# Attention stage of a four-part token kernel: the values are copied out of PSUM by VectorE instead of ScalarE, and the per-group lists of VectorE, ScalarE, GpSimd and SyncE stand in a new order

## The chip, the cores and the metric

The kernel runs on one core of one Trainium2 chip. The metric is the device time of one execution in microseconds (us), lower is better. The engines are named as in the profile: PE is TensorE (PEld its weight loads), DVE is VectorE, ACT is ScalarE, POOL is GpSimd, SP is SyncE, which here only issues DMAs. "Idle before" an instruction is the time for which its engine had nothing running.

## What is computed

Four layers run one after the other on 128 x 128 tokens of 128 features, each with a layer norm ahead of it and a residual sum behind it. The change is in the first one, graph attention:

```python
Wh = einsum('bnf,fo->bno', h, W)             # h = layernorm(x); Wh are the values
s1, s2 = Wh @ a1, Wh @ a2
e = s1[:, :, None] + s2[:, None, :]
e = where(e >= 0, e, 0.2 * e)
e = where(adj == 0, -inf, e)
x = x + einsum('bij,bjo->bio', softmax(e), Wh)
# then: x = x + moe(layernorm(x)), 16 experts, each token goes to its top 2
#       x = x + graph_conv(layernorm(x)), x = x + binary_ffn(layernorm(x))
```

The same stage already does the first half of the second layer: it norms its own result, computes the logits of 16 experts, picks the top two of each token, counts each token's place among its expert's rows, and scatters the normed tokens to those rows in HBM.

## The kernel before

The stage works on 32 groups of 4 batches, a tile of 128 partitions x 512 (four 128 x 128 blocks). Each engine has a list of steps with a lag each, and `steps` unrolls it: in turn i an engine runs its steps in the order in which the list has them, a step of lag k for group i - k. So group t passes through the turns t to t + 9, and every engine works on some ten groups in one turn. Nothing reorders an engine's instructions: one that waits holds up all that stand behind it. Between engines there are counting semaphores, `wait_done` (the step that makes my input has done group t) and `wait_free` (the one that reads my buffer is done with the group that was in it).

The steps of a group, with the lines of the profile of before:

- SP: `load_a` (L414) loads x for the first norm, `load_d` (L419) loads it again for the residual sum, `store` (L424) writes the result. `load_d` and `load_a` each have four buffers.
- DVE: `stats_a` (L528) and `moments` (L161) for the first norm; after POOL's root, `shift` (L500) and `keep_tail` (L506); `leaky` (L534), `row_max` (L539), `negate` (L544) on the scores; `inverse_sum` (L548); `add_d` (L558), which reads the attention's result from PSUM; `stats_of` (L150) and again `moments` (L161) for the second norm; `logits` (L564), `top_values` (L573), `top_experts` (L582), `onehots` (L595), `pick_rank` (L601), `sum_rank` (L606), `keep_top` (L589) and `index` (L612 to L614) for the routing.
- POOL: `root` (L448 adds epsilon, L449 raises to the power of -0.5; for the first norm of group i and the second of group i - 5 in one go), `scatter` (L480, four indirect DMAs for a group), `scattered` (waits for a scatter's landing), and for 8 turns `split_weights` (L441), which subtracts the high parts of the expert weights from the weights.
- ACT: `norm_a` (L631) and `norm_d` (L679) apply the two norms, `exp_c` (L664) is the softmax's exponential, and five copies of 128 x 512 out of PSUM: `xnT_a` (L644), `wh_b` (L650, the values), `raw` (L656, the scores into `lk`), `attT_d` (L672), `xnT_d` (L687). `split_weights` (L638) makes the weights' high parts.
- PE: `tr_a` (L702) transposes, `wh_b` (L710 the values, L714 to L717 the scores), `att_c` (L725), `av_d` (L734), `tr_e` (L742), `gate_e` (L750), `rank` (L758 to L771).

The values' buffer `wh` holds four groups. PE's `wh_b` waits until the values of the group before have been copied out of bank 1; PE's `av_d` reads the copy two turns later.

The second norm is tied in a ring: `moments` of turn i (DVE) lets POOL take `root` of turn i, after POOL's scatter of that turn; DVE's `shift` of turn i + 1 waits for the root; and POOL's scatter of turn i + 1 waits for DVE's `index` of turn i.

Of the kernel before, what the change touches and what calls it, by code (L numbers as in the profile page):

```python
# [17 lines left out]
NG = BATCH // G  # L18
# [147 lines left out]
def build(nc, xt, adj, adjT, W, WT, a12, gate_w, w12, w3, w1l, w1n, w2l, w2n, b1, b2, rows, wgt, projT, out):  # L166
# [29 lines left out]
    with ctx:  # L196
# [208 lines left out]
        with nc.Block() as block:  # L405
            @block.sync
            def _(sp):
                for r in range(8):
                    sp.sem_inc(x1_st[r], 16)

                def load_a(q, r):
                    wait_free(sp, a_xn, at8(q, r), 4)
                    alone(sp, ticks["sync"])
                    sp.dma_start(xa[:, r % 4, :], xt_v[:, bass.ds(at8(q, r) * GW, GW)]).then_inc(xa_in[r], 16)  # L414

                def load_d(q, r):
                    wait_free(sp, a_avu, at8(q, r), 4)
                    alone(sp, ticks["sync"])
                    sp.dma_start(xd[:, r % 4, :], xt_v[:, bass.ds(at8(q, r) * GW, GW)]).then_inc(xd_in[r], 16)  # L419

                def store(q, r):
                    wait_done(sp, a_avu, at8(q, r))
                    alone(sp, ticks["sync"])
                    sp.dma_start(x1_d[:, bass.ds(at8(q, r) * GW, GW)], xo[:, r, :]).then_inc(x1_st[r], 16)  # L424

                steps(sp, [(1, load_a), (14, store), (2, load_d)], NG, ring=8, turns=4)
                for r in range(8):
                    sp.wait_ge(x1_st[r], 16 * (NG // 8 + 1))

            @block.gpsimd  # L430
            def _(pool):
# [54 lines left out]

                steps(pool, [(9, scatter), (6, split_weights, 0, 8), (0, root_a, 0, DL), (0, root_both, DL, NG), (11, scattered), (0, root_d, NG, NG + DL)], NG, ring=8, turns=4)

            @block.vector
            def _(dve):  # L490

                v = nc.vector
                for s in (a_st, a_stats, a_nb, a_lk, a_rm, a_max, a_inv, a_avu, a_st2, a_x1, a_tail, a_lg, a_top, a_kept, a_idx, a_oh,
                          a_pick, a_sum, a_ix):
# [27 lines left out]
                def stats_a(q, r):  # L522
# [4 lines left out]
                    for j in range(G):  # L527
                        last = v.bn_stats(stats[:, j, :], xa[:, r % 4, cols(j)])  # L528
                    last.then_inc(a_st, 1)

                def leaky(q, r):
# [83 lines left out]

                steps(dve, [(5, add_d), (0, stats_a), (1, shift_d, NG, NG + DL), (8, logits), (5, stats_of(nc, vt, xo, a_avu, stats2, a_x1, a_st2, ring=8)), (1, shift_both, DL, NG), (8, top_values), (3, leaky), (1, shift_a, 0, DL), (8, top_experts), (3, row_max), (8, onehots), (0, moments(nc, vt, stats, a_st, mv_a, a_stats, ring=8)), (3, negate), (5, moments(nc, vt, stats2, a_st2, mv_d, a_x1, ring=8)), (8, pick_rank), (8, sum_rank), (8, keep_top), (4, inverse_sum), (8, index)], NG, ring=8, turns=4)

            @block.scalar
            def _(act):
                s_ = nc.scalar  # L620
                for s in (a_xn, a_xnT, a_whs, a_raw, a_attT, a_exp, a_xn2, a_xn2T):
                    act.sem_inc(s, CREDIT)
# [17 lines left out]
                def xnT_a(q, r):  # L640
# [3 lines left out]
                    s_.activation(xnT[:, r % 2, :], psum[0][:, :], ACT.Copy).then_inc(a_xnT, 1)  # L644

                def wh_b(q, r):
                    t = at8(q, r)
                    wait_done(act, a_wh, t)
                    wait_free(act, a_av, t, 4)
                    s_.activation(wh[:, r % 4, :], psum[1][:, :], ACT.Copy).then_inc(a_whs, 1)  # L650

# [36 lines left out]

                steps(act, [(3, raw), (4, attT_d), (6, norm_d), (2, wh_b), (1, norm_a), (3, exp_c), (5, split_weights, 0, 8), (1, xnT_a), (6, xnT_d)], NG, ring=8, turns=4)

# [1147 lines left out]
```

## Time and profile before

| | us |
|---|---|
| median of 3 runs | 1453.05 |
| lowest and highest of them | 1451.1, 1457.04 |
| the profiled execution | 1447.37 |
| its span | 1445.6 |
| the attention stage in it | to about 325 |
| busy in the span: PE, DVE, ACT, POOL | 1062.6, 906.0, 812.0, 883.7 |

The profiled execution is one of its own; its span is the time from its first instruction to its last. Busy times overlap. The stage changed here ends with POOL's last scatter; a barrier of all engines follows, so all that comes later starts from there, and a shift of this end is a shift of the whole. Start times in the rows are microseconds from the span's start. An instruction's duration includes the time in which its successor on the same engine already runs, so what one costs its engine is the distance from its start to the start of the next.

### The profile page before, as it was taken

The numbers are of one execution on the slowest core, as the hardware profiler recorded it, in microseconds if no ns is written. First come the engines' busy times: TensorE is split into PE (matmuls) and PEld (weight loads), VectorE is DVE, ScalarE is ACT, GpSimd is POOL, SyncE is SP. The second block draws the span as 40 slices with busy tenths as digits, with TensorE's granted clock in tenths as the row PEclk, the third lists the DMA queues.
The fourth block names the chain that finished last, engine by engine and source line by source line (L and its number), as shares of the span: only waits on it lengthen the run. The fifth ranks groups of instructions, "written<-read, shape, count | busy, mean of one in ns | idle before, by whom it ended". The sixth has DMA issues, their size and how long they took to land. (4 is left out here: it accounts for less than half of the span.)

```text
span 1445.6 us, 33299 instructions
## 1 busy us (share of the span) xinstructions
PE 1062.6 (74%) x7597; PEld 894.5 (62%) x7598; DVE 906.0 (63%) x4088; ACT 812.0 (56%) x2068; POOL 883.7 (61%) x962
## 2 busy tenths in 40 slices
PE   0788999832988888999999829999999934644100
PEld 0567888731877777888888727777777823543100
DVE  3599999833866566677777737899797730012222
ACT  0798999811445444655555427888788613544100
POOL 1378888862776666066666667677775660057776
PEclk9998999855999999999999959999999755555555
DMA  4323444415676666555555245444441106879643
GB/s 181 126 77 118 156 146 153 147 49 146 178 204 187 179 184 193 172 183 178 182 181 156 67 144 148 151 124 127 123 133 53 46 27 110 154 152 218 171 126 115
DMA packets 232368, 204.80 MB, mean 142 GB/s; under 512 B 93348, under 2 KB 174248, under 8 KB 231976
## 3 DMA queue, kind: packets, MB, share of 16 engines
q1 hardware_dynamic: 173576, 144.45, 34.5%
q0 software_dynamic: 25088, 44.09, 10.2%
q10 hardware_dynamic: 33568, 14.68, 4.4%
q8 instruction: 57, 0.93, 0.3%
q14 instruction: 79, 0.65, 0.1%
HBM read 89.74 MB, written 104.99 MB: 135 GB/s over the span
## 5 line engine op out<-in xcount | busy, mean ns | idle before, releaser
L944 POOL DMA_INDIRECT y_d<-yo,y_row x144 | 137.8, 957 | 121.4 <-DVE y_row L1111 52.1
L1697 POOL DMA_INDIRECT ye<-yb_d,slot x128 | 125.9, 983 | 125.1 <-DMA yb_d<-yb_s 86.4
L1018 PEld LDWEIGHTS bank<-w_s,hidT 128*128 128x128 f32 x1152 | 148.9, 192 | 41.0 <-issue 32.2
L1018 PE MATMUL bank<-w_s,hidT 128*128 x1152 | 156.3, 279 | 17.3 <-issue 12.0
L928 POOL DMA_INDIRECT xe_d<-x1s,ix x128 | 130.2, 1017 | 57.2 <-issue 29.8
L1314 POOL DMA_INDIRECT sorted_d<-sx,slot x128 | 124.5, 973 | 62.0 <-issue 34.8
L1762 DVE TENSOR_TENSOR oe<-ye,rows_b 128x512 f32<-128x512 bf16 x32 | 22.3, 697 | 216.7 <-DMA ye<-yb_d,slot 216.7
L1049 ACT ACTIVATE gate<-bank 128x256 f32<-128x256 f32 x288 | 94.7, 380 | 103.2 <-PE bank L998 76.0
L1307 POOL DMA_INDIRECT yg<-y_d,slot x128 | 123.6, 965 | 45.6 <-issue 36.3
L480 POOL DMA_INDIRECT xe_d<-xn,ix x128 | 128.2, 1002 | 36.6 <-issue 27.7
L1092 DVE COPY hidT<-bank 128x512 f32<-128x512 f32 x144 | 99.5, 691 | 77.3 <-PE bank L1007 71.4
L1716 PE MATMUL bank<-signs,xsT 128*64 x512 | 73.5, 309 | 98.2 <-DMA xsT<-sorted_d 66.4
L1042 ACT ACTIVATE xT_hi<-bank 128x256 fp32r<-128x256 f32 x144 | 55.3, 384 | 136.6 <-PE bank L977 97.2
L1716 PEld LDWEIGHTS bank<-signs,xsT 128*64 128x64 bf16 x512 | 64.0, 127 | 107.6 <-issue 104.1
L1735 ACT ACTIVATE yb_s<-bank 64x512 bf16<-64x512 f32 x128 | 68.6, 584 | 105.7 <-PE bank L1716 103.0
L996 PE MATMUL bank<-w_lo,xT_hi 128*128 x288 | 127.1, 441 | 0.0
L998 PE MATMUL bank<-w_hi,xT_hi 128*128 x288 | 114.5, 398 | 0.0
L997 PE MATMUL bank<-w_hi,xT_lo 128*128 x288 | 113.7, 395 | 0.0
L1085 DVE TENSOR_TENSOR hid<-gate,bank 128x256 f32<-128x256 f32 x288 | 106.9, 412 | 2.1 <-ACT gate L1049 2.1
L1007 PE MATMUL bank<-ident,hid 128*128 128x128 f32 x576 | 86.4, 273 | 0.2 <-issue 0.2
L1077 DVE TENSOR_TENSOR xT_lo<-bank,xT_hi 128x256 fp32r<-128x256 f32 x144 | 60.0, 417 | 31.0 <-ACT xT_hi L1042 30.9
L1118 DVE SCALAR_TENSOR_TENSOR yo<-bank,xg 128x128 f32<-128x128 f32 x144 | 43.9, 346 | 46.9 <-PE bank L1018 46.3
(258 smaller groups left out, 2973.1 us busy)
## 6 DMA issues: line engine op xcount, KB each, us to landing
xg<-xe_d SPq DMA_DIRECT2D x288, 66.0 KB
y_d<-yo SPq DMA_DIRECT2D x72, 128.0 KB
sorted_d<-zeros SPq DMA_DIRECT2D x32, 288.0 KB
xa<-in_xt_dram SPq DMA_DIRECT2D x32, 256.0 KB
xd<-in_xt_dram SPq DMA_DIRECT2D x32, 256.0 KB
x_d<-xo SPq DMA_DIRECT2D x32, 256.0 KB
x1s<-x_d SPq DMA_DIRECT2D x32, 256.0 KB
sgn_d<-sg SPq DMA_DIRECT2D x32, 256.0 KB
```

What stands on the lines that cost most here:

```text
L480: pool.indirect_dma_start(xe_d, bass.IndirectOffsetOnAxis(ap=ix1[:, r, j:j + 1], axis=0), xn2[:, r, j, :], None).then_inc(a_sc[r], 16)
L928: pool.indirect_dma_start(xe_d, bass.IndirectOffsetOnAxis(ap=ix2[:, r, j:j + 1], axis=0), x1s[:, r, j, :], None).then_inc(x1_sc[r], 16)
L944: pool.indirect_dma_start(y2_d, bass.IndirectOffsetOnAxis(ap=y_row[:, r, k:k + 1], axis=0), yo[:, r, k, :], None).then_inc(y2_sc[r], 16)
L996: mm(bh[r % 2][k][:, :], xT_hi[:, r % 4, k, :], w_lo, start=True, stop=False)
L997: mm(bh[r % 2][k][:, :], xT_lo[:, r % 4, k, :], w_hi, start=False, stop=False)
L998: last = mm(bh[r % 2][k][:, :], xT_hi[:, r % 4, k, :], w_hi, start=False, stop=True)
L1018: last = mm(by[:, k * P:(k + 1) * P], hidT[:, r % 4, k, c * P:(c + 1) * P], w3_s[:, bass.ds(experts[k], 1), c, :].rearrange("p a c -> p (a ...
L1085: last = v.tensor_tensor(hid[:, r % 4, k, :], gate[:, r % 2, k, :], bh[r % 2][k][:, HID:2 * HID], ALU.mult)
L1307: pool.indirect_dma_start(yg[:, t % 8, j, :], None, y_d, bass.IndirectOffsetOnAxis(ap=slot[:, 0, t * G + j:t * G + j + 1], axis=0)).then_i ...
L1314: pool.indirect_dma_start(sorted_d, bass.IndirectOffsetOnAxis(ap=slot1[:, t * G + j:t * G + j + 1], axis=0), sx[:, t % 8, j, :].bitcast(BF ...
L1697: pool.indirect_dma_start(ye[:, t % 8, j, :], None, yb_d, bass.IndirectOffsetOnAxis(ap=slot1[:, t * G + j:t * G + j + 1], axis=0)).then_in ...
L1716: last = mm(psum[r % 2 * BANKS + h][0:PB, k * P:(k + 1) * P], xsT[:, r, b * PB:(b + 1) * PB], signs[:, bass.ds(pats[b], 1), :].rearrange(" ...
```

## The change

The copy of the values (`wh_b` of ACT, an `activation` with Copy) becomes `keep_wh` of DVE, a `tensor_copy` from the same bank to the same buffer, with the same waits, at the same lag 2. DVE's, ACT's, POOL's and SP's lists get a new order; `load_d` has lag 6 in place of 2, `scattered` 12 in place of 11. PE's list is as it was.

```diff
-                steps(sp, [(1, load_a), (14, store), (2, load_d)], NG, ring=8, turns=4)
+                steps(sp, [(1, load_a), (14, store), (6, load_d)], NG, ring=8, turns=4)
...
-                steps(pool, [(9, scatter), (6, split_weights, 0, 8), (0, root_a, 0, DL), (0, root_both, DL, NG), (11, scattered), (0, root_d, NG, NG + DL)], NG, ring=8, turns=4)
+                steps(pool, [(9, scatter), (0, root_d, NG, NG + DL), (6, split_weights, 0, 8), (0, root_a, 0, DL), (0, root_both, DL, NG), (12, scattered)], NG, ring=8, turns=4)
...
+                def keep_wh(q, r):
+                    t = at8(q, r)
+                    wait_done(dve, a_wh, t)
+                    wait_free(dve, a_av, t, 4)
+                    v.tensor_copy(wh[:, r % 4, :], psum[1][:, :]).then_inc(a_whs, 1)
...
-                def wh_b(q, r):
-                    t = at8(q, r)
-                    wait_done(act, a_wh, t)
-                    wait_free(act, a_av, t, 4)
-                    s_.activation(wh[:, r % 4, :], psum[1][:, :], ACT.Copy).then_inc(a_whs, 1)
...
-                steps(act, [(3, raw), (4, attT_d), (6, norm_d), (2, wh_b), (1, norm_a), (3, exp_c), (5, split_weights, 0, 8), (1, xnT_a), (6, xnT_d)], NG, ring=8, turns=4)
+                steps(act, [(3, raw), (1, norm_a), (4, attT_d), (6, norm_d), (3, exp_c), (1, xnT_a), (5, split_weights, 0, 8), (6, xnT_d)], NG, ring=8, turns=4)
```

DVE in one turn of the stage's middle, from `add_d` on, before (`wh` are the values, `lk` the scores, `rn` root and shift of the norms, `mv` moments, `xo` the result):

```order
L558 SCALAR_TENSOR_TENSOR xo<-bank,rsum,xd 128x128 x4
L528 BN_STATS stats<-xa 128x6 x4
L564 TENSOR_TENSOR lg<-bank,rows_b 128x64
L150 BN_STATS stats<-xo 128x6 x4
L500 SCALAR_TENSOR_TENSOR rn<-mv,rn 128x8
L506 COPY tail<-rn 128x4x2
L573 MAX top<-lg 128x8 x4
L534 SCALAR_TENSOR_TENSOR lk<-lk 128x512
```

The same stretch of a turn in the changed kernel, where each line number behind `keep_wh` is 6 higher:

```order
L528 BN_STATS stats<-xa 128x6 x4
L570 TENSOR_TENSOR lg<-bank,rows_b 128x64
L564 SCALAR_TENSOR_TENSOR xo<-bank,rsum,xd 128x128 x4
L500 SCALAR_TENSOR_TENSOR rn<-mv,rn 128x8
L506 COPY tail<-rn 128x4x2
L579 MAX top<-lg 128x8 x4
L150 BN_STATS stats<-xo 128x6 x4
L161 BN_AGGR mv<-stats 128x2 x4
L540 SCALAR_TENSOR_TENSOR lk<-lk 128x512
```

`shift` (L500) now stands ahead of the statistics of the result (L150), directly behind `add_d`, and the turn begins with the statistics of x. The end of the same turn on DVE, before:

```order
L161 BN_AGGR mv<-stats 128x2 x4
L601 TENSOR_TENSOR picked<-oh,bank 128x128
L606 TENSOR_REDUCE pick<-picked 128x8
L589 COPY top<-top 128x8
L548 RECIPROCAL rsum<-rsum 128x4
L612 CAST slot<-pick 128x4
L613 TENSOR_SCALAR slot<-pick 128x4
L614 CAST ix<-pick 128x4
```

And in the changed kernel:

```order
L161 BN_AGGR mv<-stats 128x2 x4
L535 COPY wh<-bank 128x512
L607 TENSOR_TENSOR picked<-oh,bank 128x128
L554 RECIPROCAL rsum<-rsum 128x4
L612 TENSOR_REDUCE pick<-picked 128x8
L595 COPY top<-top 128x8
L618 CAST slot<-pick 128x4
L619 TENSOR_SCALAR slot<-pick 128x4
L620 CAST ix<-pick 128x4
```

The copy of the values stands behind the moments of the second norm, and the reciprocal has moved between the two steps of the rank. ACT in turn 6, from `raw` on, before and, in the second piece, in the changed kernel (`xn<-xa` is the first norm, `xn<-xo` the second):

```order
L656 ACTIVATE lk<-bank 128x512
L672 ACTIVATE attT<-bank 128x512
L679 ACTIVATE xn<-xo,rn 128x128 x4
L650 ACTIVATE wh<-bank 128x512
L631 ACTIVATE xn<-xa,rn 128x128 x4
L664 ACTIVATE att,rsum<-lk,rmax 128x128 x4
L638 ACTIVATE w_hi<-w_lo 128x1024
L644 ACTIVATE xnT<-bank 128x512
```

```order
L656 ACTIVATE lk<-bank 128x512
L637 ACTIVATE xn<-xa,rn 128x128 x4
L672 ACTIVATE attT<-bank 128x512
L679 ACTIVATE xn<-xo,rn 128x128 x4
L664 ACTIVATE att,rsum<-lk,rmax 128x128 x4
L650 ACTIVATE xnT<-bank 128x512
L644 ACTIVATE w_hi<-w_lo 128x1024
```

The first norm has moved ahead of the copy of the attention, the copy of the values is gone, and the transposed input of the next product (`xnT`) stands ahead of the weights' high part.

## Rows read from the trace of the kernel before

**Rows 1.** The page, its first line: the span.

```profile
span 1445.6 us, 33299 instructions
```

**Rows 2.** Two stretches: length, busy PE, PEld, DVE, ACT, POOL; granted clock, DMA share, GB/s.

```profile
88.00:136.00 48.00, 40.50 (x288) 34.48 (x289) 46.29 (x237) 42.30 (x116) 41.74 (x37) 0.89 0.31 95
136.00:262.00 126.00, 119.02 (x967) 101.75 (x965) 121.82 (x813) 124.17 (x366) 104.62 (x105) 1.00 0.47 150
```

**Rows 3.** Timeline of POOL, one turn: start, duration, engine, line, operation, [idle before].

```profile
206.18 0.26 POOL L448 TENSOR_SCALAR rn<-mv 128x8 f32<-128x8 f32 x1
206.52 1.67 POOL L449 TENSOR_TENSOR rn<-rn,mhalf 128x8 f32<-128x8 f32 x1
...
212.31 0.96 POOL L480 DMA_INDIRECT xe_d<-xn,ix  x1 [0.30 <-ACT xn L631]
213.30 0.26 POOL L448 TENSOR_SCALAR rn<-mv 128x8 f32<-128x8 f32 x1
```

**Rows 4.** Timeline of POOL: first indirect DMA of turns 9, 14, 32; the last one.

```profile
88.52 1.23 POOL L480 DMA_INDIRECT xe_d<-xn,ix  x1 [0.20 <-issue]
...
135.91 1.10 POOL L480 DMA_INDIRECT xe_d<-xn,ix  x1 [0.19 <-issue]
...
265.58 1.10 POOL L480 DMA_INDIRECT xe_d<-xn,ix  x1 [0.20 <-issue]
...
318.00 0.95 POOL L480 DMA_INDIRECT xe_d<-xn,ix  x1 [0.30 <-issue]
```

**Rows 5.** Timeline of DVE: start of turn 14; turn 23, from `add_d` to `add_d`.

```profile
133.98 1.11 DVE L558 SCALAR_TENSOR_TENSOR xo<-bank,rsum,xd 128x128 f32<-128x128 f32 x4
...
198.41 1.13 DVE L558 SCALAR_TENSOR_TENSOR xo<-bank,rsum,xd 128x128 f32<-128x128 f32 x4
...
204.54 0.29 DVE L601 TENSOR_TENSOR picked<-oh,bank 128x128 f32<-128x128 bf16 x1
204.86 0.28 DVE L606 TENSOR_REDUCE pick<-picked 128x8 f32<-128x128 f32 x1
...
205.45 1.13 DVE L558 SCALAR_TENSOR_TENSOR xo<-bank,rsum,xd 128x128 f32<-128x128 f32 x4
...
208.23 0.17 DVE L500 SCALAR_TENSOR_TENSOR rn<-mv,rn 128x8 f32<-128x8 f32 x1
```

**Rows 6.** Timeline of ACT, the copy of the values and what follows it.

```profile
209.99 0.57 ACT L650 ACTIVATE wh<-bank 128x512 f32<-128x512 f32 x1
210.47 1.63 ACT L631 ACTIVATE xn<-xa,rn 128x128 f32<-128x128 f32 x4
```

**Rows 7.** Timeline of DVE in the expert stage: a copy of 128 x 512 from PSUM.

```profile
400.98 0.69 DVE L1092 COPY hidT<-bank 128x512 f32<-128x512 f32 x1 [0.46 <-issue]
401.59 0.74 DVE L1085 TENSOR_TENSOR hid<-gate,bank 128x256 f32<-128x256 f32 x2
```

**Rows 8.** Groups of DVE instructions, 142 to 256 us: busy, mean ns | idle before.

```profile
L558 DVE SCALAR_TENSOR_TENSOR xo<-bank,rsum,xd 128x128 f32<-128x128 f32 x63 | 17.8, 342 | 0.9 <-DMA x_d<-xo 0.9
```

**Rows 9.** Timeline of DVE in the fill: the leaky step of group 1.

```profile
52.58 0.69 DVE L534 SCALAR_TENSOR_TENSOR lk<-lk 128x512 f32<-128x512 f32 x1 [2.68 <-ACT lk L656]
```

**Rows 10.** Timeline of POOL from turn 5: root, then the first split of weights.

```profile
61.14 0.24 POOL L448 TENSOR_SCALAR rn<-mv 128x8 f32<-128x8 f32 x1 [5.29 <-DVE mv L161]
...
63.84 2.37 POOL L441 TENSOR_TENSOR w_lo<-w_lo,w_hi 128x1024 fp32r<-128x1024 f32 x1 [0.71 <-ACT w_hi L638]
```

**Rows 11.** Timeline of DVE: the shift of turn 6.

```profile
64.24 1.99 DVE L500 SCALAR_TENSOR_TENSOR rn<-mv,rn 128x8 f32<-128x8 f32 x1
```

**Rows 12.** Timeline of DVE in turn 11: `keep_top`.

```profile
112.27 2.61 DVE L589 COPY top<-top 128x8 f32<-128x8 f32 x1
```

**Rows 13.** Timeline of POOL in turn 11: the split of weights.

```profile
112.46 2.38 POOL L441 TENSOR_TENSOR w_lo<-w_lo,w_hi 128x1024 fp32r<-128x1024 f32 x1
```

**Rows 14.** Timeline of DVE in turn 8: first step of `index`.

```profile
86.73 0.15 DVE L612 CAST slot<-pick 128x4 int32<-128x4 f32 x1
```

**Rows 15.** Timeline of POOL in turn 8: the power.

```profile
86.65 1.67 POOL L449 TENSOR_TENSOR rn<-rn,mhalf 128x8 f32<-128x8 f32 x1
```

More of the change, by code:

```diff
@@ L492, in _ @@
                 v = nc.vector
-                for s in (a_st, a_stats, a_nb, a_lk, a_rm, a_max, a_inv, a_avu, a_st2, a_x1, a_tail, a_lg, a_top, a_kept, a_idx, a_oh,
+                for s in (a_whs, a_st, a_stats, a_nb, a_lk, a_rm, a_max, a_inv, a_avu, a_st2, a_x1, a_tail, a_lg, a_top, a_kept, a_idx, a_oh,
                           a_pick, a_sum, a_ix):
@@ L614, in index @@
                     v.tensor_copy(ix1[:, r, :], pick[:, :, 0]).then_inc(a_ix, 1)
-                steps(dve, [(5, add_d), (0, stats_a), (1, shift_d, NG, NG + DL), (8, logits), (5, stats_of(nc, vt, xo, a_avu, stats2, a_x1, a_st2, ring=8)), (1, shift_both, DL, NG), (8, top_values), (3, leaky), (1, shift_a, 0, DL), (8, top_experts), (3, row_max), (8, onehots), (0, moments(nc, vt, stats, a_st, mv_a, a_stats, ring=8)), (3, negate), (5, moments(nc, vt, stats2, a_st2, mv_d, a_x1, ring=8)), (8, pick_rank), (8, sum_rank), (8, keep_top), (4, inverse_sum), (8, index)], NG, ring=8, turns=4)
+                steps(dve, [(0, stats_a), (8, logits), (5, add_d), (1, shift_both, DL, NG), (1, shift_a, 0, DL), (8, top_values), (5, stats_of(nc, vt, xo, a_avu, stats2, a_x1, a_st2, ring=8)), (0, moments(nc, vt, stats, a_st, mv_a, a_stats, ring=8)), (1, shift_d, NG, NG + DL), (3, leaky), (8, top_experts), (3, row_max), (8, onehots), (3, negate), (5, moments(nc, vt, stats2, a_st2, mv_d, a_x1, ring=8)), (2, keep_wh), (8, pick_rank), (4, inverse_sum), (8, sum_rank), (8, keep_top), (8, index)], NG, ring=8, turns=4)
             @block.scalar
@@ L620, in _ @@
                 s_ = nc.scalar
-                for s in (a_xn, a_xnT, a_whs, a_raw, a_attT, a_exp, a_xn2, a_xn2T):
+                for s in (a_xn, a_xnT, a_raw, a_attT, a_exp, a_xn2, a_xn2T):
                     act.sem_inc(s, CREDIT)
```

## Prediction

> **What bounds the kernel now.** I read the span first [rows 1], then the busy times by stretch, then one turn of the middle engine by engine. The change touches only the stage that ends with POOL's last scatter [rows 4]; behind it stands a barrier, so I look for what moves that end. From 136 to 262 us four engines look full: PE 119, DVE 122, ACT 124 of 126 us [rows 2], POOL 105, and by busy time POOL is the idlest. The timeline says the opposite: POOL's turn goes power, four indirect DMAs with a gap of 0.30 before each that no other engine ends, root again, from 206.18 to 213.30, which is 7.12 [rows 3]. The shift on DVE begins at 208.23, just behind the power's end at 206.52 + 1.67 = 208.19: there DVE waits for POOL [rows 3, 5]. In the turn ahead of it DVE needs 7.04 from `add_d` to `add_d` [rows 5]. So POOL sets the pace at 7.12, and DVE has 0.08 to spare. With the split of weights (2.38 us [rows 13]) the turn of POOL is 7.12 + 2.33 = 9.45; from 88.52 to 135.91 five turns take 47.4 [rows 4], 9.48 each. The 18 turns from there to 265.58 take 129.7, 7.2 each. Behind that POOL goes on alone to 318.00.
>
> **What the change removes and adds, in the middle of the stage.** On ACT the copy of the values goes: 209.99 to 210.47, 0.48 a turn [rows 6]. ACT falls from about 7.0 to 6.5 a turn. While POOL or DVE sets the pace that is worth nothing.
>
> On DVE the same copy comes. The trace has it only from another bank, in the expert stage: 128 x 512 of float32 from PSUM, whose successor starts 401.59 - 400.98 = 0.61 later [rows 7]. I take 0.61. From below ACT's 0.48 bounds it [rows 6], from above the full duration, 0.69 [rows 7]. The new order gives a little back: from the product with the ranks to its sum DVE spends 204.86 - 204.54 = 0.32 on an instruction of 0.29 [rows 5], since the sum waits for it, and the reciprocal, 0.09 of DVE, now runs inside that distance; against it the first step of `index` has lost the reciprocal ahead of it and waits for the sum some 0.05. DVE's turn becomes 7.04 + 0.61 - 0.09 + 0.02 = **7.58**, between 7.4 and 7.7.
>
> That is more than POOL's 7.12, so DVE takes over the pace. POOL's root of a turn waits for the second moments, which end 6.1 into DVE's turn (the statistics of x, logits, `add_d`, shift and so on, by their distances in the turn of rows 5); root, power and issue take 0.34 + 1.67 + 0.19, so POOL's next scatter starts 0.8 into DVE's next turn, is through at 5.9, and POOL idles the rest. The shift's place is 0.78 + 0.12 + 1.04 = 1.94 into the turn, 1.2 behind the power's end: it no longer waits.
>
> The 18 turns cost 18 x 7.58 = 136.4. At their start POOL's scatter stands 135.91 - 133.98 = 1.9 behind DVE's turn [rows 4, 5], at their end 0.8; POOL eats this lead before it must wait. So POOL needs 136.4 - 1.1 = 135.3 where it needed 129.7: **+5.6**. By the bounds of the turn it is +2.5 to +8. Copying off DVE's end of the list delays nobody else: PE's next product into bank 1 comes about 2 us after the copy's end, and PE's `av_d` reads it a turn later.
>
> **The fill.** Here ACT and PE set the pace at first. DVE's leaky step of group 1 starts at 52.58, behind an idle time of 2.68 that ACT's copy of the scores ends [rows 9]. ACT then waits for neither the product of the values nor its copy ahead of `norm_a`; walked through, `exp_c` of group 0 comes 1.3 earlier and that leaky step at about 51.4, 1.1 earlier. In turn 5 the statistics of x stand ahead of `add_d` instead of between it and the second moments, 0.8 more; the root of turn 5 [rows 10] moves from 61.14 to about 59.1.
>
> In turns 6 to 8 POOL's split of weights stands behind the root. Split and DVE's shift collide: the split starts at 63.84, the shift at 64.24 and lasts 1.99 where its like takes 0.17 [rows 5, 10, 11], to the end of the split; from there to the next root are 2.5 us. In the new order shift has its place 0.9 earlier in the turn and the split comes later on ACT's list, so the shift gets in first, and it is the leaky step, which also reads two tiles of SBUF, that is held to the end of the split. Behind that stand only `row_max`, `negate` and the moments, 1.7 us to the root in turns 6 and 7. The three turns that took 25.2 take about 22.7 by that walk. Together the first scatter comes 4.6 earlier. The walk leaves out some fifteen hand-overs of 0.04, as 208.19 to 208.23 above [rows 3, 5], so I take **-4**, with 0 (the lock only changes its victim) and -6 as ends.
>
> Turns 9 to 13 stay at POOL's 9.45: `keep_top` runs into the split as before (2.61 for a copy of 8 columns, to the split's end [rows 12, 13]), and DVE's 0.5 more disappears in that wait. If the split were not there, these five turns would cost 2.3 more.
>
> **SP, POOL's list and the end of the stage.** `load_d` waits for `add_d` of four groups before; at lag 2 it held back the load of x and the store behind it in SP's list until one turn before use, at lag 6 both go three turns ahead. DVE lost 0.9 to such stores in 16 turns [rows 8]; the gain lies inside turns counted above. The first loads no longer share the rings with xd, but PE's first product sets the pace there, so nothing. `scattered` a turn later frees the rows of `xn2` a turn later, still two turns ahead of need. In turns 32 to 40 DVE has less to do than POOL, and the sequence of POOL's work is the same: 318.00 moves with turn 32.
>
> **The sum.** -4 + 5.6 = +1.6: 1447.37 + 1.6 = 1449.0 for an execution like the profiled one (span 1447.4). The median of the runs shown is 5.7 above the profiled execution, so the forecast is **1454.7**.
>
> **A rule weighed against this.** From 0.08 to 0.37 us into the power POOL and DVE work side by side: the power starts at 86.65, the cast of `index` at 86.73 and takes its usual 0.15 [rows 14, 15], the two steps behind it too. Under the split a copy of 8 columns is held for its whole length [rows 12, 13]. The Trainium skill ("SBUF — State Buffer", section "Who interferes with whom") has one rule for both: a VectorE copy within SBUF and a GpSimd instruction use one shared pair of ports, and whoever has it keeps it for the whole instruction. The split agrees; the power, in its first third, does not.
>
> **The rivals.**
> *The power holds `keep_top`* (slower). In the new rhythm the power runs from 6.5 to 8.2 of DVE's turn, and `keep_top` and `index`, which before stood beside indirect DMAs, come at 7.3 to 7.5, in its middle, of which no row tells. Held to 8.2, DVE's turn ends at 8.5, and the ring holds itself there: 18 x 8.5 - 1.8 = 151.2, +21.5, with the fill +17.5, **1470.6**. It decides as soon as DVE and not POOL sets the pace. Against it stand rows 14 and 15. 0.10.
> *The clock falls.* PE's granted clock is 1.00 in the middle and 0.89 where PE waits for more than 1 us in a turn [rows 2]. PE would now wait 0.5 a turn. With dips as in the split turns PE's 7.0 of work become about 8; +8 to +15. 0.06.
> *The fill gains nothing*: +5.6, **1458.7**. 0.12.
> *POOL keeps the pace*, because the copy fits into waits of DVE that I don't see: 18 x 7.12 = 128.2, -1.5, with the fill -5.5, **1447.6**. DVE's 122 of 126 [rows 2] speaks against it. POOL's work is the floor, so much more than -7.5 can't be had. 0.08.
>
> **How the numbers follow.** The forecast's case has 0.64, from 1451 to 1461. 0.5% is 7.3 us, about what a measurement of this kernel can tell from no change. Faster by more needs the last rival and the best fill: 0.07. Slower by more: the first two, and 0.04 from a turn near 7.7 with a poor fill: 0.20. The rest, 0.73, is within. The range of 1447.5 to 1466 leaves out the first rival, part of the second and a sliver below.
>
> **What would show it.** In the profile of the changed kernel: `keep_wh` at 0.69 and 0.61 to its successor; DVE's turn from 136 to 270 at 7.58 with hardly an idle time; POOL idle 0.4 a turn ahead of root, behind moments; first scatter at 84.5; turn 32's scatter at 267.3 plus or minus 3; last scatter near 320; ACT idle about 0.5 to 1 a turn. `keep_top` lasting 0.16 there refutes the first rival, about 1.0 confirms it. I am wrong if POOL still goes at 7.12, if the first scatter is not ahead of 88.5, or if the clock in the middle is under 1.00.

## The result: 0.6% slower, 1462 us, and the profile after

The kernel with the copy of the values on DVE and the new lists takes **1461.98 us** (median of 4 runs, 1460.75 to 1462.96); the kernel before, timed beside it, 1452.07 (1451.07 to 1457.04). The ratio of the two, with its 95% interval, is **1.0061 [1.0035, 1.0086]** (the quotient of the two medians is 1.0068). The forecast of 1454.7 was 7.3 too low; the time lies in the range, and in the case "slower by over 0.5%", which had 0.20, not in the one that had 0.73.

The profiled execution has a span of 1460.6 us. The middle of the stage and the split turns, by stretch (columns as in [rows 2]):

```profile
core 0: us, PE busy (x) PEld busy (x) DVE busy (x) ACT busy (x) POOL busy (x), PEclk, DMA share, GB/s
88.00:136.00 48.00, 38.73 (x287) 31.78 (x286) 47.08 (x243) 39.38 (x108) 41.95 (x36) 0.96 0.34 106
156.00:270.00 114.00, 103.68 (x837) 86.99 (x837) 111.61 (x710) 104.00 (x303) 94.71 (x90) 1.00 0.47 147
```

DVE is busy for 98% of the middle, ACT for 91% where it was 99%, and the granted clock is 1.00. One turn of DVE, from the copy to where its next turn's statistics begin, shows no idle time (timeline: start, duration, engine, line, operation):

```profile
209.03 0.65 DVE L535 COPY wh<-bank 128x512 f32<-128x512 f32 x1
209.61 0.27 DVE L607 TENSOR_TENSOR picked<-oh,bank 128x128 f32<-128x128 bf16 x1
...
210.12 0.16 DVE L595 COPY top<-top 128x8 f32<-128x8 f32 x1
...
210.38 0.16 DVE L620 CAST ix<-pick 128x4 int32<-128x4 f32 x1
210.45 0.86 DVE L528 BATCH_NORM_STATS2 stats<-xa 128x6 f32<-128x128 f32 x4
```

The copy costs 209.61 - 209.03 = 0.58 here. A little earlier in the same turn stands the leaky step:

```profile
206.72 0.66 DVE L540 SCALAR_TENSOR_TENSOR lk<-lk 128x512 f32<-128x512 f32 x1
...
208.46 0.28 DVE L601 TENSOR_TENSOR oh<-count,idx 128x128 bf16<-128x128 f32 x1
```

POOL in the same place, to be set against [rows 3]:

```profile
204.31 1.10 POOL L480 DMA_INDIRECT xe_d<-xn,ix  x1 [0.19 <-issue]
...
206.97 1.23 POOL L480 DMA_INDIRECT xe_d<-xn,ix  x1 [0.30 <-issue]
208.51 1.09 POOL L480 DMA_INDIRECT xe_d<-xn,ix  x1 [0.30 <-issue]
209.63 0.26 POOL L448 TENSOR_SCALAR rn<-mv 128x8 f32<-128x8 f32 x1
209.97 1.68 POOL L449 TENSOR_TENSOR rn<-rn,mhalf 128x8 f32<-128x8 f32 x1
211.84 1.10 POOL L480 DMA_INDIRECT xe_d<-xn,ix  x1 [0.19 <-issue]
```

From scatter to scatter 211.84 - 204.31 = 7.53. POOL does not idle ahead of its root, as the forecast had it: the last indirect DMA ends at 208.51 + 1.09 = 209.60 and the root starts at 209.63. In place of an idle time its third and fourth indirect DMAs last 1.23 and 1.09 where before has 0.96 [rows 3]: one starts while DVE's leaky step runs (206.72 to 207.38), the other while `onehots` does. DVE waits for nobody in that turn. The power runs from 209.97 to 211.65, and `keep_top` (L595, 210.12) stands in the middle of it with its 0.16. The first scatters of turns 9, 14 and 32, and the last one, as in [rows 4]:

```profile
87.17 1.23 POOL L480 DMA_INDIRECT xe_d<-xn,ix  x1 [0.20 <-issue]
...
135.27 1.10 POOL L480 DMA_INDIRECT xe_d<-xn,ix  x1 [0.19 <-issue]
...
272.38 1.10 POOL L480 DMA_INDIRECT xe_d<-xn,ix  x1 [0.19 <-issue]
...
325.67 0.96 POOL L480 DMA_INDIRECT xe_d<-xn,ix  x1 [0.30 <-issue]
```

The stage ends 7.7 later than in the first profile of before (318.00). The first scatter gained 1.3 (88.52 to 87.17) and not 4, and the 18 turns took 137.1 in place of 129.7.

### The profile page after: what moved, and what is told of

Read it like the earlier page. It is cut to its first block and busy times, and to the rows that moved or that the text cites. A ratio compares the mean times of both kernels' runs of the same rounds, so it can differ in the third digit from the quotient of the medians.

```text
span 1460.6 us, 33299 instructions
## 1 busy us (share of the span) xinstructions
PE 1064.5 (73%) x7597; PEld 893.6 (61%) x7598; DVE 922.1 (63%) x4120; ACT 803.3 (55%) x2036; POOL 889.1 (61%) x962
## 5 line engine op out<-in xcount | busy, mean ns | idle before, releaser
L1018 PE MATMUL bank<-w_s,hidT 128*128 x1152 | 156.2, 279 | 17.9 <-issue 12.9
L480 POOL DMA_INDIRECT xe_d<-xn,ix x128 | 134.9, 1054 | 37.9 <-issue 29.8
L1007 PE MATMUL bank<-ident,hid 128*128 128x128 f32 x576 | 86.8, 273 | 0.0
```

The costliest lines, as they stand in the source:

```text
L480: pool.indirect_dma_start(xe_d, bass.IndirectOffsetOnAxis(ap=ix1[:, r, j:j + 1], axis=0), xn2[:, r, j, :], None).then_inc(a_sc[r], 16)
L1018: last = mm(by[:, k * P:(k + 1) * P], hidT[:, r % 4, k, c * P:(c + 1) * P], w3_s[:, bass.ds(experts[k], 1), c, :].rearrange("p a c -> p (a ...
```

## The experiments

Twelve kernels, in three groups of four; the kernels of a group ran on one chip with the kernel before beside them. All ratios are to that. The times "S9", "S14", "S32" and "last" are the starts of POOL's first scatter of turns 9, 14 and 32 and of its last one, "x" is the start of DVE's first statistics of x, in us of each kernel's own trace.

| kernel | median | ratio [95%] | x | S9 | S14 | S32 | last |
|---|---|---|---|---|---|---|---|
| before, first profile | 1452.07 | | 25.0 | 88.5 | 135.9 | 265.6 | 318.0 |
| before_again | 1457.00 | 1.0012 [0.9997, 1.0028] | 25.1 | 89.3 | 136.8 | 267.7 | 320.0 |
| after | 1461.98 | 1.0061 [1.0035, 1.0086] | 32.3 | 87.2 | 135.3 | 272.4 | 325.7 |
| after_again | 1464.40 | 1.0062 [1.0044, 1.0080] | 32.1 | 88.0 | 136.1 | 271.7 | 325.0 |
| copy_only | 1468.64 | 1.0075 [1.0046, 1.0103] | 32.2 | 90.5 | 138.5 | 276.5 | 329.2 |
| orders_only | 1456.32 | 1.0001 [0.9983, 1.0019] | 25.2 | 85.7 | 133.4 | 266.9 | 320.0 |
| half_copy | 1459.93 | 1.0030 [1.0009, 1.0051] | 32.0 | 86.8 | 134.6 | 268.0 | 321.1 |
| first_loads_after | 1458.34 | 1.0024 [1.0007, 1.0041] | 24.9 | 83.1 | 131.2 | 267.8 | 321.1 |
| first_loads_before | 1456.92 | 1.0013 [0.9995, 1.0031] | 24.7 | 90.5 | 138.0 | 269.1 | 321.5 |
| after_one_more | 1461.50 | 1.0046 [1.0029, 1.0063] | 25.1 | 84.5 | 132.6 | 268.2 | 321.5 |
| before_one_less | 1459.13 | 1.0028 [1.0013, 1.0043] | 32.1 | 92.2 | 139.6 | 269.3 | 321.7 |
| split_on_dve | 1448.65 | 0.9943 [0.9926, 0.9959] | 25.2 | 88.8 | 129.5 | 260.5 | 312.8 |
| split_late | 1445.05 | 0.9924 [0.9908, 0.9941] | 25.2 | 84.9 | 121.2 | 250.9 | 309.2 |
| after_split_late | 1456.76 | 1.0007 [0.9991, 1.0022] | 32.3 | 84.5 | 122.5 | 258.8 | 317.1 |

### Which half of the change costs

**copy_only** is before with `keep_wh` on DVE behind the second moments, every other list as it was.

```diff
-steps(act, [(3, raw), (4, attT_d), (6, norm_d), (2, wh_b), (1, norm_a), ...
+steps(act, [(3, raw), (4, attT_d), (6, norm_d), (1, norm_a), ...
-steps(dve, [..., (5, moments of xo), (8, pick_rank), ...
+steps(dve, [..., (5, moments of xo), (2, keep_wh), (8, pick_rank), ...
```

> The kernel before with the copy of the values alone moved to DVE (behind the second moments in DVE's list), all lists otherwise in their old order. Theory A (DVE's 0.6 us a turn is the cost): DVE's turn in the middle of the stage goes from 7.12 to 7.65, without the 0.1 that the new order gives back; POOL's last scatter comes 6 to 9 us later than before; the time is 6 to 9 us above before. Theory B (the new order of the lists is what costs, the copy hides): the time is within 2 us of before and DVE's turn stays at 7.12.

Measured: a turn of 7.57 in the middle, S9 90.5, last 329.2, ratio 1.0075. So the copy costs without the new lists too, and more than was expected: the last scatter comes 11.2 and 9.2 later than in the two profiles of before, and the medians differ by 12.9 (1468.64 and 1455.70). Part of it is not the copy: x comes late, at 32.2. Against before_one_less, a kernel further down that has x as late (32.1) and the copy on ACT, the last scatter is 7.5 later (329.2 and 321.7), within the 6 to 9; 1.3 of that is one turn behind the split that takes 8.44 there and 7.13 in before_one_less, of which more below.

**orders_only** is after with the copy back on ACT, behind `norm_d`.

```diff
-steps(act, [(3, raw), (1, norm_a), (4, attT_d), (6, norm_d), (3, exp_c), ...
+steps(act, [(3, raw), (1, norm_a), (4, attT_d), (6, norm_d), (2, wh_b), (3, exp_c), ...
```

> The kernel before with the new lists of DVE, ACT, POOL and SP, but the copy of the values still on ACT, behind norm_d. Theory A: POOL keeps the pace at 7.12, DVE's turn has 0.1 to spare, and the fill is a little shorter; the time is 0 to 4 us below before. Theory B (the order costs): 5 us or more above before, with turns of 7.4 or more.

Measured: ratio 1.0001; S9 85.7, 3 earlier than before, but a turn of 7.27 where before has 7.12, which neither theory had. The view of waits from 156 to 262 us (engine, what it was about to do <- for whom: us in total, times, longest) shows a wait of DVE:

```profile
PE bank L766 <- DVE oh L595: 6.0, 14, 0.7
...
DVE picked L601 <- PE bank L771: 2.9, 14, 0.2
```

DVE makes `onehots`, PE counts with it, and DVE's `pick_rank` waits 0.2 in each of 14 turns. In both kernels 0.86 lie between the starts of the two steps; in the old list the moments of x fill them, in the new one they stand elsewhere. DVE's turn without this wait is 7.06, as before (7.04), so the new lists give DVE no time back here. So even without the copy the new lists make DVE's turn longer than POOL's.

**half_copy** is after with only 256 of the 512 columns copied; half of the values is left out, and the product reads the other half twice.

```diff
-v.tensor_copy(wh[:, r % 4, :], psum[1][:, :])
+v.tensor_copy(wh[:, r % 4, 0:256], psum[1][:, 0:256])
```

> The changed kernel with only the first 256 of the 512 columns of the values copied, and the product with the attention reading these two blocks twice, so that half of the values is left out. Theory A: DVE's turn is 7.53 - 0.27 = 7.26, and the time falls by 4 to 5 us against the changed kernel. Theory B (DVE is not what sets the pace in the changed kernel): the turn stays at 7.53.

Measured: a turn of 7.28 (7.26 expected), ratio 1.0030. So the pace of the changed kernel does follow DVE's copy. Against no copy (7.27) half a copy costs nothing: `keep_wh` stands just ahead of `pick_rank`, in DVE's wait for PE. Half of the copy fits into this wait, the other half does not: 7.53. With the old lists, the same whole copy takes the turn from 7.12 to 7.57. Both ways to the new kernel meet at about 7.55, which is what the forecast said by the copy alone.

### Why the fill gained 1.3 and not 4

From the root of turn 5 to that of turn 8 before takes 25.2, and the walk through the fill gave 22.7 for the new lists; after takes 22.0 (62.98 to 84.98). But all of it came late: the root of turn 5 stands at 62.98, not at 59.1. DVE's first statistics, on x, stand at 32.3 in after and at 25.0 in before. **first_loads_after** holds ACT's two loads of weights until SP has issued its first two loads of x:

```diff
+act.wait_ge(s_first, 2)          # SP raises it behind each of its first two loads of x
 act.dma_start(w12_s[:, :, :], w12).then_inc(s_w, 16)
```

> The changed kernel, with ACT's two loads of the expert weights (6 MB) held back until SP has issued its first two loads of x. In the profile of the changed kernel the weights were issued 0.03 us ahead of the first load of x and that load was seen at 32.3, against 25.0 before, where x came 0.04 us ahead. Theory C (which of the two is issued first decides the fill): the first statistics of x start near 25, the second ones by 36.6 or earlier, and POOL's first scatter comes about 3 us earlier than 87.2; the time falls by about 3 us. Theory D (the order of SP's loads, without xd between them, is what delayed it, or chance): the first statistics stay near 32 or move without the first scatter moving.

Measured: statistics at 24.9, S9 83.1, ratio 1.0024. That gives the 4 back. It also moves the loads by 1 us, so it does not tell whether their order or their start counts. **first_loads_before** does the same to before:

> The kernel before with ACT's weight loads held until SP has issued its first two loads of x; everything is computed. In the kernel after the same edit brought the first statistics from 32.3 to 24.9 and the first scatter from 87.2 to 83.1. Theory C: in the kernel before x is ahead of the weights already, so the first statistics stay at 25.0 and the second (36.6) come at 26.4, the first scatter comes at 88.5 or up to 1 earlier, since the first product and not x sets the pace of the fill there: time within 1.5 of before. Rival: the second load of x counts, which landed at 36.6: the first scatter 2 to 4 earlier and the time too.

Measured: x at 24.7 and 26.3 in place of 25.1 and 37.0, yet S9 90.5 and the ratio 1.0013. The second load of x came 11 us earlier and bought nothing; the third came at 44.0 in place of 42.6. **before_again** and **after_again**, unchanged kernels, asked whether the order is chance:

> The kernel before, unchanged, profiled once more, because behind the stage that was changed the profiled execution of the kernel after and of all four experiments so far stand 3 to 8 us further from the one of before than at the stage's own end. Theory 1: the profiled execution of before was itself a short one (1447.4, below all of its timed runs), and its later stages are what was short: the first scatter comes at 88.5 and the last at 318 again, within 0.5, but the last ye is stored at 1441 to 1445 in place of 1438.4. Theory 2: the later stages do depend on the change: everything comes within 1 us of the first profile of before, last ye at 1438.4. For the first loads: the first statistics of x stood at 25.0, with the load of x issued 0.04 ahead of the weights' loads; if the order of issue is fixed by the program it is 25.0 again, if it varies from execution to execution it can be 32.

> The kernel after, unchanged, profiled and timed on the same chip as the others of this group. Theory C (which of ACT's weight loads and SP's first load of x is issued first decides when x lands) was shown by holding the weights back; what is open is whether the order is the program's or chance. If the program's: first statistics of x at 32.3, first scatter 87.2, turn 32's scatter 272.4, last scatter 325.7 again, all within 0.5. If chance: they can be at 25, 83.5, 268.5 and 322. The turn of DVE in the middle is 7.53 in either case, and the turn with the fallen clock (9.3 between two scatters) comes again at the same place, turn 15 to 16, if it is the program's.

Measured: 25.1 and 32.1. It is the program's. The timeline of the first issues in before_again, with the first statistics of x:

```profile
21.82 0.82 SPq L414 DMA_DIRECT2D xa<-in_xt_dram  x2
21.86 0.41 ACTq L623 DMA_DIRECT2D w_lo<-in_w_dram  x1
...
25.08 0.87 DVE L528 BATCH_NORM_STATS2 stats<-xa 128x6 f32<-128x128 f32 x4 [1.44 <-DMA xa<-in_xt_dram]
```

The same of after_again:

```profile
21.67 0.41 ACTq L629 DMA_DIRECT2D w_lo<-in_w_dram  x1
21.70 0.82 SPq L414 DMA_DIRECT2D xa<-in_xt_dram  x2
...
32.06 0.87 DVE L528 BATCH_NORM_STATS2 stats<-xa 128x6 f32<-128x128 f32 x4 [8.44 <-DMA xa<-in_xt_dram]
```

The order turns over by 0.07 us, and from the issue of x to its statistics it is 3.3 us in the first and 10.4 in the second. What makes ACT earlier? The step that went from ACT took its line of preparation along: each engine raises the semaphores of its own steps once at the start, ACT eight of them ahead of its weight loads in before, seven in after. **after_one_more** adds one instruction to after, **before_one_less** moves one in before:

```diff
 # after_one_more, ACT's list in after
+act.sem_inc(s_more, CREDIT)      # nobody reads it
 act.dma_start(w12_s[:, :, :], w12)
 # before_one_less, ACT's list in before
-for s in (a_xn, a_xnT, a_whs, a_raw, ...):
+for s in (a_xn, a_xnT, a_raw, ...):
     act.sem_inc(s, CREDIT)
 act.dma_start(w12_s ...); act.dma_start(w3_s ...)
+act.sem_inc(a_whs, CREDIT)
```

> The kernel after, with one thing added: ACT raises one more semaphore, which nobody reads, ahead of its two weight loads. In all profiles of kernels whose copy is on ACT (before, before_again, orders_only, split_on_dve) the first load of x is issued 0.04 to 0.05 ahead of the weights' and the first statistics of x stand at 25.0 to 25.2; in all with the copy on DVE (after, after_again, copy_only, half_copy) the weights' loads are 0.02 to 0.03 ahead and the statistics stand at 32.0 to 32.3, whatever the lists of SP are. The copy on ACT brings with it one credit that ACT raises ahead of its loads, about 0.07 us. Theory D: this one instruction is the difference. Then the loads of the weights are issued 0.04 behind that of x, the first statistics come at 25, the first scatter at 83.5 to 84.5 in place of 87.2 to 88.0, the time is 3 to 4 below after. Rival: it is something else in ACT's program (its length, where its code lies): 32 and 87.5 again.

> The kernel before, with the credit for the copy of the values raised by ACT behind its two weight loads in place of ahead of them; nothing else. Theory D, the other way round: the weights' loads are issued 0.02 to 0.03 ahead of the first load of x, and the first statistics come at 32 in place of 25. In copy_only, whose lists are those of before, the first scatter then stood at 90.5 against 88.5 and 89.3: the time is 1 to 3 above before. Rival (something else in ACT's program): 25 and 89, time as before.

Measured: the one goes from 32.1 to 25.1 and from S9 88.0 to 84.5, the other from 25.1 to 32.1 and from 89.3 to 92.2. The first issues of after_one_more:

```profile
21.65 1.29 SPq L415 DMA_DIRECT2D xa<-in_xt_dram  x3
21.70 0.41 ACTq L631 DMA_DIRECT2D w_lo<-in_w_dram  x1
...
25.12 0.87 DVE L529 BATCH_NORM_STATS2 stats<-xa 128x6 f32<-128x128 f32 x4 [1.55 <-DMA xa<-in_xt_dram]
```

So the theory holds in both directions: one semaphore instruction of ACT is worth 3.5 us in after and 3 in before, at S9, where two profiles of one kernel differ by 0.8. In the medians after_one_more is at 1.0046 and after_again at 1.0062; these two intervals overlap, so the gain in time is seen in the traces and only probable in the medians. The new lists and the copy have thus moved S9 by -4.4 with x early (89.3 and 88.5, mean 88.9, to 84.5), as forecast, and lost 3.1 of it to a load that the diff does not name. The 84.5 is partly luck: the root of turn 5 is at 60.29 in after_one_more, 1.3 earlier than in before on the mean where the walk had 2.0, and the three turns behind it take 3.2 less where it had 2.5.

### Does POOL's split of weights hide DVE's longer turn?

**split_on_dve** is before with the subtraction (L441) on DVE, behind the reciprocal, at the same lag.

```diff
-steps(pool, [(9, scatter), (6, split_weights, 0, 8), (0, root_a, 0, DL), ...
+steps(pool, [(9, scatter), (0, root_a, 0, DL), ...
-steps(dve, [..., (4, inverse_sum), (8, index)], ...
+steps(dve, [..., (4, inverse_sum), (6, split_weights, 0, 8), (8, index)], ...
```

> The kernel before with the subtraction that splits the weights (turns 6 to 13) moved from POOL to DVE, behind the reciprocal; everything is computed. Theory of the prediction: POOL sets the pace of 9.45 in the turns with the split, 7.12 of its own and 2.33 for the subtraction; DVE's leaky step, two inputs of 512 columns, takes 0.68, so one of 1024 columns about 1.3, which makes DVE's turn 7.04 + 1.3 = 8.3 there and frees keep_top (2.4 held, 0.16 free). Five turns at 8.3 for 9.45 are -5.8, turns 6 to 8 give another 0 to -2: first scatter 86.5 to 88.5, the scatter of turn 14 at 128 to 130 in place of 135.9, last scatter 310 to 312, time 6 to 8 below before. Rival: PE, granted 0.82 to 0.89 in that stretch, and ACT set the pace once POOL is relieved: turn 8.8 to 9.2, gain 1.5 to 3. Second rival: PE's clock falls lower still since work and waits are packed otherwise: no gain.

Measured: turns 10 to 12 at 8.14 in place of 9.45 (turn 9 at 8.61, turn 13 at 7.71), ratio 0.9943. S14 is in the expected range (128 to 130), S9 and the last scatter are a little above theirs. The groups of DVE from 97.4 to 121.8 us (busy, mean ns):

```profile
L529 DVE TENSOR_TENSOR w_lo<-w_lo,w_hi 128x1024 fp32r<-128x1024 f32 x3 | 3.6, 1192 | 0.0
...
L589 DVE COPY top<-top 128x8 f32<-128x8 f32 x3 | 0.5, 160 | 0.0
```

The subtraction takes DVE 1.19 where it took POOL 2.38 [rows 13], and `keep_top` is back from 2.4 to 0.16. But POOL is not rid of it. Its timeline in the same place:

```profile
102.34 0.26 POOL L443 TENSOR_SCALAR rn<-mv 128x8 f32<-128x8 f32 x1
102.68 2.69 POOL L444 TENSOR_TENSOR rn<-rn,mhalf 128x8 f32<-128x8 f32 x1
105.57 1.10 POOL L475 DMA_INDIRECT xe_d<-xn,ix  x1 [0.20 <-issue]
```

The power takes 2.69 and not 1.67: it is stretched where DVE subtracts (102.64 to 103.83). POOL's turn is 7.12 + 1.02 = 8.14, DVE's 7.04 + 1.1 = 8.14; both fit.

**split_late** takes both halves of the split out of turns 5 to 13 and puts them into turns 33 to 41, where POOL's scatters alone set the pace. The end of the lists of ACT and DVE:

```diff
+steps(act, [..., (6, xnT_d), (9, split_weights, NG - 8, NG)], ...
+steps(dve, [..., (8, index), (10, split_weights, NG - 8, NG)], ...
```

> The kernel before, with both halves of the split of the weights (ACT's copy and the subtraction, this one on DVE) moved from turns 5 to 13 into turns 33 to 41, where POOL's scatters alone set the pace and DVE and ACT stand idle for 5 and more of every 15 us; everything is computed. split_on_dve gave 0.9943 of before, with 8.14 a turn in turns 9 to 13. Theory of the prediction (a turn costs what its slowest engine needs): turns 9 to 13 go at POOL's 7.12 in place of 9.45, 5 x 2.33 = -11.7, turns 6 to 8 at about 7.1 in place of 8.4 on the mean, -3 to -4, and the end of the stage stays as it is: last scatter 303 to 305, time 13 to 16 below before. Rival 1: the subtractions hold back POOL's descriptors at the end of the stage (DVE and POOL share a port), 8 x 1.2 = up to 10 lost again: -5. Rival 2: the loads of the weights still run until then and the clock stays low for longer: PE sets a pace of 8 in turns 9 to 13: -8 to -10.

Measured: **0.9924 [0.9908, 0.9941]**, 1445.05 us, the best of all. S9 is 4.4 earlier than in before_again, from S9 to S14 it takes 36.2 in place of 47.4, 7.24 a turn. Together that is 15.6, and the turns from S14 to S32 take another 1.2 less; before_again has a turn of 8.4 with a fallen clock there, the first profile of before has not and takes as long as split_late (129.7 and 129.8). The end of the stage gives 5.9 back: from S32 to the last scatter it takes 58.3 in place of 52.4. The timeline of POOL there, and of DVE beside it:

```profile
297.06 0.96 POOL L475 DMA_INDIRECT xe_d<-xn,ix  x1 [0.30 <-issue]
...
299.59 1.96 POOL L475 DMA_INDIRECT xe_d<-xn,ix  x1 [0.30 <-issue]
301.85 1.96 POOL L475 DMA_INDIRECT xe_d<-xn,ix  x1 [0.30 <-issue]
```

```profile
299.50 3.49 DVE L529 TENSOR_TENSOR w_lo<-w_lo,w_hi 128x1024 fp32r<-128x1024 f32 x3
```

An indirect DMA of POOL takes 1.96 and not 0.96 where it starts beside DVE's subtraction of two tiles of SBUF. That is the first rival in its expectation, at 6 of its "up to 10". The move took a cost off one busy stretch and onto the engine that is critical in the next.

**after_split_late** is the same edit in after.

> The kernel after with the same edit as split_late; everything is computed. The prediction held that turns 9 to 13 hide DVE's longer turn behind POOL's 9.45 and that without the split they would show it. If so, turns 9 to 32 all go at DVE's 7.53 here and at 7.12 in split_late: 23 x 0.41 = 9.4, of which the new lists give back what they give in the fill (-3 to +2): this kernel 7 to 12 above split_late, where after is 7 to 9 above before. Rival: DVE's 7.53 in the middle is itself a consequence of the turns before it (a rhythm that sets in behind the split), then both go at 7.1 to 7.3 and the two differ by under 4.

Measured: turns 10 to 14 take 7.52 or 7.53 each, as in the middle; S9 to S32 takes 174.3, in split_late 166.0, difference 8.3; the medians differ by 11.7. So with the split gone from there, the copy on DVE costs in the split turns as well, and the forecast's step on them (0.5 more of DVE disappears behind the split) is borne out from the other side: S9 to S14 is 48.1 against 47.4 in the kernels with the split, 38.0 against 36.2 in those without, so the split hid 1.1 of 1.8.

## Why the prediction was right in its mechanism and wrong in its size

Set against both profiles of each kernel (after and after_again, before and before_again), by the terms of its sum:

| term | forecast | measured |
|---|---|---|
| first scatter | -4 (0 to -6) | 87.6 - 88.9 = -1.3 |
| turns 9 to 14 | 0 | 48.1 - 47.4 = +0.7 |
| turns 14 to 32 | +5.6 (+2.5 to +8) | 136.4 - 130.3 = +6.1 |
| turn 32 to the last scatter | 0 | 53.3 - 52.4 = +0.9 |
| end of the stage | +1.6 | +6.3 |
| time | +1.6 | +9.9 and +9.4 |

The miss at the stage's end is mostly the first term. With x early, in after_one_more, the stage ends at 321.5, against 319.0 for before (mean of two): +2.5, near the forecast's 1.6. The late load of x brings 3.5 more (after_again, 325.0). In the medians this is less clear: after_one_more is still at 1.0046. How the 2.5 divide between lists and copy isn't settled by orders_only, which ends at 320.0: it has one of the turns with a fallen clock (8.6, see below) and after_one_more has none.

**The turn of DVE: right.** 7.58 forecast, 7.53 found. `keep_wh` lasts 0.65 and costs 0.58, against 0.69 and 0.61 forecast from the expert stage [rows 7]. DVE took the pace over from POOL: it waits for nobody in the middle, and halving its copy shortens the turn by 0.25. Of the 0.07 that the new lists were to give back, 0.04 is seen between copy_only (7.57) and after (7.53). The 18 turns take 135.6 in after_again against 135.3 forecast; in after they take 137.1, since one of them has a fallen clock (below). POOL's lead gave back 0.6 of the 1.1 (in after_again turns 14 and 15 take 7.13 and 7.35), and four turns of 7.59 to 7.78 took 0.7.

**How POOL falls back to DVE's pace: wrong.** The forecast had POOL idle for 0.4 a turn ahead of its root, waiting for DVE's second moments. From 156 to 270 us POOL's root has 1.5 us of idle time in 15 turns. POOL is held earlier in the turn instead: its third indirect DMA starts beside the leaky step and its fourth beside `onehots`, 0.27 and 0.13 longer than the 0.96 of before, and 7.12 + 0.40 is 7.52. A POOL that runs ahead meets these steps of DVE and is pushed back, so that the pace is still DVE's. That this holds POOL back in place of the moments is read from the rows; no run took the collision away. Before has the same hold now and then: two of its 18 turns take 7.7, with a DMA of 1.48 and one of 1.42.

**The fill: the step "The first loads no longer share the rings with xd, but PE's first product sets the pace there, so nothing" failed.** x landed 7 us later, because ACT's weight loads went ahead of it by 0.03. The forecast looked at what SP's list does to x and not at what the removal does to the engine that issues the weights. With the order restored by one instruction, S9 is 84.5, the forecast's own number, by two misses of 0.7 that cancel. The lock did change its victim as the walk had it: the leaky step of turn 7 takes 1.85 and not 0.66 and is held by POOL's split, here in two rows of after (timeline):

```profile
72.57 2.35 POOL L441 TENSOR_TENSOR w_lo<-w_lo,w_hi 128x1024 fp32r<-128x1024 f32 x1 [0.59 <-ACT w_hi L644]
...
73.62 1.85 DVE L540 SCALAR_TENSOR_TENSOR lk<-lk 128x512 f32<-128x512 f32 x1
```

**Turns 9 to 13: nearly right.** `keep_top` is held as before, five times 2.10 in place of 2.37 on the mean; the pace stays at 9.45 but for the first of these turns, which takes 10.28 against 9.59. There, too, POOL's third indirect DMA starts beside the leaky step and takes 1.50.

```profile
L595 DVE COPY top<-top 128x8 f32<-128x8 f32 x5 | 10.5, 2099 | 0.0
```

**The end: 318.00 "moves with turn 32" failed by 0.9.** Turn 32 takes 7.19 in place of 6.49, since the second and third indirect DMAs take 1.52 and 1.09 beside the same two steps of DVE. Orders_only has the same 7.19 without the copy and copy_only 6.51 with it, so these 0.7 come with the new lists.

**Power holds `keep_top` (0.10): refuted.** `keep_top` lasts 0.16 in the middle of the power. The case that the forecast feared from the rule in the Trainium skill ("SBUF — State Buffer", section "Who interferes with whom": the engine that has the shared pair keeps it for the whole instruction) did not come in any turn from 156 to 270. But the power takes 2.69 in place of 1.67 beside DVE's subtraction of two tiles (above), which started 0.04 ahead of it, so the two do collide, at the power's start at least.

**The clock falls (0.06): not in the middle.** It is 1.00 from 156 to 270. It does fall in one place, behind the split, and did so in before_again as well. The stretches of after:

```profile
136.00:141.00 5.00, 3.02 (x25) 2.84 (x25) 5.00 (x35) 4.71 (x16) 3.98 (x6) 0.86 0.61 188
141.00:146.00 5.00, 5.00 (x22) 4.60 (x23) 4.86 (x33) 3.65 (x9) 4.20 (x4) 0.50 0.16 54
```

and of before_again:

```profile
136.00:141.00 5.00, 3.02 (x30) 2.55 (x28) 4.85 (x36) 3.29 (x9) 3.89 (x5) 0.99 0.58 190
141.00:146.00 5.00, 5.00 (x25) 5.00 (x26) 4.82 (x28) 4.27 (x14) 4.38 (x5) 0.50 0.43 129
```

In both, PE does 3.02 of work in 5 us and then has 5.00 of 5 at 0.50, which is 1.2 GHz. DVE waits for PE, and POOL's scatter for DVE's `ix`, here in after:

```profile
151.03 1.10 POOL L480 DMA_INDIRECT xe_d<-xn,ix  x1 [1.48 <-DVE ix L620]
```

The turn from 15 to 16 takes 8.6 in after and 7.35 in after_again, 8.4 in before_again and in first_loads_before, 8.4 to 8.6 in copy_only, orders_only and half_copy, 7.1 in before_one_less: up to 1.5 in an execution, and not an effect of the change. The first profile of before has none of it.

**The base.** The forecast added 1.6 to a profiled execution of 1447.37 and then the 5.7 by which the median was above it. That was the right way to do it: the first profile of before ends its stage 2 us ahead of before_again (318.0, 320.0) and needs 1127.6 from there to the end of the span, where before_again needs 1135.2 and after, after_again and after_one_more 1134.9, 1136.8 and 1134.5. Read against that one profile, the later stages would seem to have lost 7 us; they have lost nothing.

**What stays open.** The stage explains 6.3 of 9.4 to 9.9 us. The other 3 are in no stretch of the traces: behind the stage all profiles but the first of before need 1134 to 1140, and which one needs more follows neither the copy nor the lists (before_one_less 1140.0, copy_only 1138.9, after 1134.9). Single profiles differ by as much, so where the 3 us are isn't shown.

## What to carry to other kernels

Moving a step moves its preparation too. List for every engine that loses or gains a step what stands ahead of its first DMA, and which other queue's first DMA it races: here 0.07 us of ACT decided 7 us of waiting for x and some 3 us of the stage. Work taken off a fully loaded stretch is only free where it goes if it holds up nothing there: the subtraction left turns 6 to 13 for 15.6 us, and took 6 back by holding POOL's indirect DMAs at the end of the stage. An engine that has fallen back to another's pace need not show it as idle time: here POOL shows it as longer DMAs. And profile the kernel before twice: the one at hand was 8 us short in stages that nobody had touched.

## What the runs showed of the hardware

**Two DMAs issued 0.03 us apart on two queues: here the order decides.** In six profiles x is issued first and its statistics stand at 25.0 to 25.2 (before, before_again, orders_only, after_one_more, split_on_dve, split_late); in six the weights are first and they stand at 32.0 to 32.3 (after, after_again, copy_only, half_copy, before_one_less, after_split_late). The view of the DMA queues from 21.5 to 26 us (queue, kind: packets, MB, share), for before:

```profile
q10 hardware_dynamic: 32, 1.05, 54.6%
q1 hardware_dynamic: 144, 0.26, 29.2%
```

and for after:

```profile
q10 hardware_dynamic: 32, 1.05, 55.2%
q1 hardware_dynamic: 80, 0.16, 23.6%
```

q10 is ACT's queue with the weights, 1.05 MB in 32 packets, 33 KB each; q1 is SP's with x, some 2 KB a packet. By 26 us all 144 packets of the first x have come in before, and 80 in after. The Trainium skill ("DMA: Bandwidth & Descriptors", section "Queues, rings and completion order") says that each DMA engine takes turns between the queues that have work, one whole packet at a time. If its packets are those of the profile, the times agree with it: an engine that alternates gives each 2 KB of x a turn behind 33 KB of weights. A packet of weights takes 55.2% of 16 engines x 4.5 us / 32 = 1.24 us, so 8 or 9 packets of x for each engine would take 10 to 11 (an estimate from these rows), and it took 32.3 - 21.8 = 10.5. Why 0.04 us of lead let all of x through ahead of the weights is not shown by any view.

**A DVE instruction with two inputs in SBUF holds POOL:** beside the subtraction of 1.2 us the power goes from 1.67 to 2.69 and an indirect DMA from 0.96 to 1.96. Beside the leaky step of 0.66 an indirect DMA takes 1.22 to 1.52, beside `onehots` of 0.28 about 1.09. The other way round, POOL's subtraction makes DVE's copy of 8 columns 2.4 long on the mean (88 to 136 us of before), and beside POOL's power it lasts its usual 0.16.
